# A fused Perceiver block on one core: which row groups the 32-row score products use, and how the queries are turned

## The chip, the cores and the metric

The kernel runs on one core of a Trainium2 chip. The metric is the device time of one execution in microseconds (us). Five engines work side by side, each on its own instruction stream and joined by semaphores: TensorE (PE, matrix products into PSUM), VectorE (DVE), ScalarE (ACT), GpSimd (POOL) and SyncE (SP), which here only issues DMAs.

## The reference

Two latent arrays of 128 x 256 (batch b = 0, 1) pass through six layers. The part that matters here is the fourth, a cross attention of 16 heads of 16 numbers over all 4096 context rows, with rounded queries, keys, values and weights:

```python
q = (x @ Wq + bq).reshape(1, B * N, H, hd)            # H = 16 heads, hd = 16
q = _fq_sym(q * scale, axis=-1)                       # rounded to 127 steps per query and head
attn = jax.nn.softmax(einsum('bhqd,bhkd->bhqk', q, k))
attn = _fq_unsigned(attn, axis=-1)                    # rounded to 255 steps of the row's maximum
out = einsum('bhqk,bhkd->bhqd', attn, v)
```

Since the weights are rounded against the maximum of their row, each row's maximum over 4096 scores has to be known before its exponentials are made. Ahead of this layer stand another cross attention (16 heads of 128), a mixing layer and a layer of 8 experts; behind it a small dilated attention and a feed-forward layer of 8-bit blocks.

## The kernel before

The first 462 us are the first cross attention with the layers of batch 0 up to the queries woven in; PE is busy without a break there. Then comes the stage that the change touches, `pe_attention` and its partners. It runs over 32 units u (a batch and a head, 128 queries by 4096 keys each), and each unit has four slots q of 1024 keys. In a slot

- PE makes the unit's *second* scores, two products of 512 keys (`pe_second`), into one of two pairs of PSUM banks; ACT makes their exponentials (L1888);
- PE makes two *first* scores (`pe_first`), 12 products ahead of the seconds, into one of three PSUM banks; DVE takes their maximum over 512 keys (L1895), and POOL makes the unit's bias out of eight such maxima (L2014 to L2021);
- in slots 0 and 1 PE multiplies the turned exponentials of unit u - 2 with the values: 16 products of 16 columns (`attend`, L1911). SP turns the exponentials by DMA (`sp_attention`, L1982);
- one piece of a *side* program (mixing, experts and queries of batch 1; output, dilated attention and feed-forward of batch 0) stands behind the first scores. `woven` gives each piece its slot. All side pieces share one half of a PSUM bank, so PE waits in the next slot (`pe_leave`) until a piece has been copied out.

Each engine executes in the order written. A score product has only 32 rows: four column groups of the keys lie on four groups of 32 partitions (`kT`), and the query's 16 numbers stand twice in each of the four (`qT`), since a key is held in two parts. `score_block(n)` says on which row group and in which columns block n (0 to 7) of a unit lies: blocks 0 to 7 are on row groups 0, 1, 2, 3, 0, 1, 2, 3. The second scores of slot q are blocks 2q and 2q + 1. The first scores of slot q are blocks 2q + 4 and 2q + 5 (modulo 8), and the `^ 2` in L1857 exchanges them with the pair that lies on the other two row groups.

The queries of a batch: DVE rounds them into `q_rows` (L1776, twice, for the two halves of a 32-row group), POOL copies them to the other three groups (L1817), and one DMA turns all 16 heads (`sp_queries`, L1824). For batch 1 this DMA stands on SP behind the turning of unit `QU_TURNED` = 12. The first score of batch 1 is made in slot 2 of unit 14 and waits for it. Tile names in the trace are those of the memory that is reused: `v_space` are the queries, `cT` the exponentials, `c_nat` the turned exponentials.

Of the kernel before, what the change touches and what calls it, by code (L numbers as in the profile page):

```python
# [57 lines left out]
QUARTERS = 4  # L58
QU_TURNED = 12

# [36 lines left out]
def steps(text):  # L97
# [13 lines left out]
EX_DVE = steps("logits best gap where where_f plus_one first second coef0 coef1 coef a0 a1 a2 a3 a4 a5 a6 a7 bias")  # L111
QU_PE = steps("xT q")
QU_ACT = steps("xT")
QU_DVE = steps("biased amax clamp inverse over up both0 both1")
AT_PE = steps("yT0 out0 yT1 out1")
# [25 lines left out]
    "prod7+add6 coefT+add7 bias add8"  # L141
QU_WOVEN = "norm xT q both+spread"
OUT_WOVEN = ("gather0 yT0 out0 added0", "gather1 yT1 out1 added1")
DIL_WOVEN = "norm apply own xT nat s0 s1+exp0 t0+exp1 t1+den pv"
FF_WOVEN = "norm applied units scaled round back pause aT g0 u0 g1+mid0 u1 g2+mid1 units0 u2+scaled0 g3+round0 u3+mid2 back0 mid3 mT0 "\
    "units1 scaled1 round1 back1 pause mT1 down"
QU_AT = dict(norm=(29, 1), apply=(29, 3), xT=(30, 1), q=(30, 3), both=(31, 0), spread=(31, 0))

# [64 lines left out]
class Tiles:  # L213


    def __init__(self, nc, stack):
# [18 lines left out]
        self.qT = upper[:, 0:UNITS * P].rearrange("p (b h c) -> p b h c", b=B, c=P)  # L235
        self.q_rows = upper[:, UNITS * P:2 * UNITS * P].rearrange("p (b h g r) -> p b h g r", b=B, h=H1, g=KG)
        self.v_int = space[:, 0:KT * D // 2].bitcast(FP16).rearrange("p (t d) -> p t d", d=D)
# [1306 lines left out]
def pe_mix(pe, m, x, s, b, room, at):  # L1544
# [3 lines left out]
    if b > 0:  # L1548
        pe.wait_ge(s["added"], UNITS)
        pe.wait_ge(s["qu_turned"], 16 * b)  # L1550
    pe.wait_ge(s["mix_in"], 16 * 7)
# [193 lines left out]
def dve_queries(dve, m, s, b, room, at):  # L1745
# [21 lines left out]
    dve.reciprocal(qi, qs).then_inc(sem, 1)  # L1767
    yield at["both"]
    dve.wait_ge(sem, QU_DVE["inverse"])
# [4 lines left out]
    dve.wait_ge(s["v_rounded_pool"], KT // 4)  # L1774
    for part in range(2):
        dve.tensor_scalar(m.q_rows[:, b, :, 0, part * HD1:(part + 1) * HD1], heads, ROUND, -ROUND, ALU.add,  # L1776
                          ALU.add).then_inc(sem, 1)


def pe_queries(pe, m, s, b, room, at):  # L1780
    sem = s[f"qu_pe{b}"]
    yield at["xT"]
    pe.wait_ge(s[f"ln{b}"], NORM_STEPS * NORM["attend"])
    pe_turn_batch(pe, m, m.xn[:, b, :], room[0]).then_inc(sem, 1)
    yield from pe_leave(pe, room, at["xT"], s[f"qu_act{b}"], QU_ACT["xT"])
    yield at["q"]
    pe.wait_ge(s[f"qu_act{b}"], QU_ACT["xT"])
    pe.wait_ge(s["wq1_in"], 32)
    pe_times(pe, m, b, m.wq1, room[1][:, 0:D]).then_inc(sem, 1)
    yield from pe_leave(pe, room, at["q"], s[f"qu_dve{b}"], QU_DVE["biased"])  # L1790


def act_queries(act, m, s, b, room, at):
    sem = s[f"qu_act{b}"]
    yield at["xT"]
    act.wait_ge(s[f"qu_pe{b}"], QU_PE["xT"])
    act_latents(act, m, b, room[0]).then_inc(sem, 1)


# [12 lines left out]
def pool_queries(pool, m, s, b, room, at):  # L1812
    yield at["norm"]
    pool_normed(pool, m, s, b, NORM["attend"], room, m.x_res[:, b, :], m.xn[:, b, :])
    yield at["spread"]
    pool.wait_ge(s[f"qu_dve{b}"], QU_DVE["both1"])
    pool.tensor_copy(m.q_rows[:, b, :, 1:KG, :], spread(m.q_rows[:, b, :, 0, :], 2, KG - 1)).then_inc(  # L1817
        s["qu_pool"], 1)


def sp_queries(sp, m, s, b):

    sp.wait_ge(s["qu_pool"], b + 1)
    sp.dma_start_transpose(m.qT[:, b], flat(m.q_rows[:, b])).then_inc(s["qu_turned"], 16)  # L1824

# [23 lines left out]
def pe_first(pe, m, s, n):  # L1849

    if n == 0:
        pe.wait_ge(s["exp"], UNITS)
    if n % (NB * H1) == 0:
        pe.wait_ge(s["qu_turned"], 16 * (n // (NB * H1) + 1))
    if n > 2:
        pe.wait_ge(s["q_max"], n - 2)
    pe_scores(pe, m, n // NB, m.bank(n % 3), n % NB ^ 2).then_inc(s["q_first"], 1)  # L1857

# [659 lines left out]
def perceiver(nc, t):  # L2518
    pe, act, dve, pool, sp = nc.tensor, nc.scalar, nc.vector, nc.gpsimd, nc.sync
    with ExitStack() as stack:  # L2520
# [28 lines left out]
        with ExitStack() as local:  # L2549
# [5 lines left out]
            queries = woven(QU_WOVEN, experts["add8"] + 1)  # L2555
            output = woven(OUT_WOVEN[0], queries["both"] + 1) | woven(OUT_WOVEN[1], NC * (H1 + 1) + 1)
            dilated = woven(DIL_WOVEN, output["added1"] + 1)
# [83 lines left out]
```

## Time and profile before

| | us |
|---|---|
| median of three runs | 698.59 (698.45 to 702.17) |
| profiled execution, its own time | 700.33 |
| span of that execution in the trace | 699.0 |
| PE busy | 659.5 (94%) |
| DVE busy | 573.9 (82%) |
| ACT busy | 413.6 (59%) |
| POOL busy | 389.1 (56%) |
| clock granted to TensorE, mean over the span | 0.873 of full |

The span is the time from the first to the last instruction in the trace. A product counts as busy from its start to its modelled end, also where it waits in the array, so the busy share of PE says little by itself; the granted clock (1.00 is 2.4 GHz, 0.50 is 1.2 GHz) has to be read beside it.

### The profile page before, as it was taken

To read this page: it belongs to the slowest core of one execution; us is meant where nothing else is said; L and a number is where in the kernel's file an instruction comes from. 1 tells how busy PE (TensorE), PEld (TensorE's weight loads), DVE (VectorE), ACT (ScalarE), POOL (GpSimd) and SP (SyncE) were. 2 spreads that over 40 slices of the span, in tenths; PEclk is the share of its full clock that TensorE was granted. 3 is DMA by queue.
4 is the path that set the end of the run, shared out by engine and by line. 5 is a ranking of instruction groups with operands and counts; after the bars stand their busy time and mean duration, and the time that the engine had idled before them with its cause. 6 is when DMAs were issued, how large, how long until landed. Compare 5 with 4: busy or idle time off the path is not lost. (4 is left out here: it accounts for less than half of the span.)

```text
span 699.0 us, 13832 instructions
## 1 busy us (share of the span) xinstructions
PE 659.5 (94%) x5080; PEld 400.2 (57%) x5080; DVE 573.9 (82%) x1029; ACT 413.6 (59%) x689; POOL 389.1 (56%) x500
## 2 busy tenths in 40 slices
PE   9899999999999999999999999888899699989996
PEld 7456766666666767767676667634354234333462
DVE  5998978887897797899898687987888697999555
ACT  5744454445444555647546345378889597799831
POOL 5878557585576636789963444555546333345401
PEclk9999999999999999999999999976568555555589
DMA  9565899656658599989867876679999699799900
GB/s 309 150 151 129 166 188 182 136 138 143 143 129 157 130 197 230 160 203 178 192 140 164 167 168 147 140 138 225 216 175 177 114 198 177 128 180 168 168 1 8
DMA packets 351219, 112.06 MB, mean 160 GB/s; under 512 B 317096, under 2 KB 347824, under 8 KB 351152
## 3 DMA queue, kind: packets, MB, share of 16 engines
q1 hardware_dynamic: 351152, 111.17, 78.1%
q8 instruction: 41, 0.67, 0.4%
q14 instruction: 26, 0.21, 0.1%
HBM read 31.97 MB, written 0.26 MB: 46 GB/s over the span
## 5 line engine op out<-in xcount | busy, mean ns | idle before, releaser
L1061 PE MATMUL psum<-c_nat,eT 128*128 128x256 f16 x1536 | 187.9, 273 | 1.5 <-ACT u_sb L1235 1.2
L1895 DVE TENSOR_REDUCE tops<-psum 128x1 f32<-128x512 f32 x256 | 160.2, 681 | 23.0 <-PE psum L1846 22.2
L1888 ACT ACTIVATE cT<-psum,bias,q_scale 128x1024 f16<-128x1024 f32 x128 | 153.2, 1202 | 27.1 <-PE psum L1846 25.6
L1033 PE MATMUL psum<-cT,qk 128*128 128x512 f16 x744 | 165.6, 379 | 0.1
L1061 PEld LDWEIGHTS psum<-c_nat,eT 128*128 128x128 f16 x1536 | 147.2, 98 | 24.5 <-issue 2.3
L1846 PE MATMUL psum<-kT,v_space 32*128 32x512 f16 x512 | 111.6, 556 | 14.3 <-DVE tops L1895 5.9
L1033 PEld LDWEIGHTS psum<-cT,qk 128*128 128x128 f16 x744 | 72.6, 98 | 82.3 <-issue 1.2
L1273 DVE TENSOR_REDUCE neg_max<-psum 128x1 f32<-128x2048 f32 x32 | 73.2, 2287 | 24.2 <-PE psum L1033 23.9
L1261 DVE TENSOR_TENSOR e_lo<-e_all,e_hi 128x2048 f16<-128x2048 f32 x32 | 87.8, 2744 | 0.0
L1204 ACT ACTIVATE e_all<-psum,neg_max 128x2048 f32<-128x2048 f32 x32 | 63.1, 1970 | 15.4 <-DVE neg_max L1275 15.4
L1846 PEld LDWEIGHTS psum<-kT,v_space 32*128 32x128 f16 x512 | 24.0, 97 | 77.6 <-DVE tops L1895 31.7
L859 ACT ACTIVATE qT<-psum 128x128 f32<-128x128 f32 x31 | 8.6, 279 | 99.8 <-PE psum L828 90.2
L777 POOL TENSOR_TENSOR xn<-k_int,k_scale 128x256 f32<-128x256 bf16 x32 | 23.7, 740 | 70.7 <-DVE k_int L1341 38.6
L1209 ACT CAST e_hi<-e_all 128x2048 f16<-128x2048 f32 x32 | 60.8, 1899 | 1.5 <-DMA eT<-e_hi 0.5
L2016 POOL TENSOR_SCALAR least<-least,tops 128x1 f32<-128x1 f32 x64 | 23.1, 360 | 51.7 <-DVE tops L1895 50.7
L1047 PE MATMUL psum<-wkv,cT 128*128 128x512 f16 x192 | 46.7, 379 | 2.5 <-DVE xn L1327 2.5
L1911 PEld LDWEIGHTS psum<-v_space,c_nat 128*128 128x128 f16 x1024 | 32.2, 103 | 28.9 <-issue 17.2
L778 POOL TENSOR_TENSOR k_parts<-k_int,k_scale 128x256 f16<-128x256 bf16 x32 | 46.9, 1464 | 0.0
L747 POOL TENSOR_TENSOR u_parts<-u_sb,u_parts 128x256 f16<-128x256 f32 x30 | 31.5, 1050 | 23.4 <-ACT u_parts L1240 23.3
L1911 PE MATMUL psum<-v_space,c_nat 128*128 128x16 f16 x1024 | 37.7, 174 | 3.6 <-DVE mid L2306 1.0
L750 POOL TENSOR_TENSOR wvo_parts<-wvo_h,wvo_parts 128x512 f16<-128x512 f32 x30 | 36.7, 1222 | 0.0
L2014 POOL TENSOR_SCALAR least<-tops 128x1 f32<-128x1 f32 x32 | 12.1, 379 | 43.1 <-DVE tops L1895 42.9
(283 smaller groups left out, 984.4 us busy)
## 6 DMA issues: line engine op xcount, KB each, us to landing
wvo_h<-in_L_xattn_Wv SPq DMA_DIRECT2D x30, 128.0 KB, 2.5
wvo_h<-in_L_xattn_Wo SPq DMA_DIRECT2D x30, 128.0 KB, 2.3
wqk_h<-in_L_xattn_Wq SPq DMA_DIRECT2D x28, 128.0 KB, 2.4
wqk_h<-in_wkT SPq DMA_DIRECT2D x28, 128.0 KB, 2.7
mx_land<-in_mx_weights SPq DMA_DIRECT2D x8, 384.0 KB, 4.1
v_space<-in_ctx SPq DMA_DIRECT2D x4, 512.0 KB, 5.6
cT<-in_ctx SPq DMA_DIRECT2D x2, 1024.0 KB, 9.0
c_nat<-in_expert_wT SPq DMA_DIRECT2D x2, 1024.0 KB, 6.7
```

Of the source, the lines that this page charges most:

```text
L778: pool.tensor_tensor(hi, ints, scale, ALU.mult).then_inc(s["k_cut"], 1)
L1033: ins = pe.matmul(s_ps[:, n * 512:(n + 1) * 512], c.qk[:, u % 2, q_part, k, :], m.cT[:, b, c_part, 4 * n:4 * n + 4, k, :], start=(k, q_par ...
L1047: ins = pe.matmul(kv_ps, m.cT[:, kt // KTB, c_part, kt % KTB, k, :], d.wkv[w_part][:, k, :], start=(k, w_part, c_part) == (0, 0, 0), stop= ...
L1061: ins = pe.matmul(u_ps, c.eT[:, v % 2, e_part, j, :], m.c_nat[:, v // H0, c_part, j, :], start=(j, e_part, c_part) == (0, 0, 0), stop=(j, ...
L1204: act.activation(c.e_all[:, :], s_ps, ACT.Exp, bias=c.neg_max[:, u % 2:u % 2 + 1], scale=1.0 / UP, accum_out=c.row_sum[:, u:u + 1]).then_i ...
L1209: act.copy(c.e_hi[:, :], c.e_all[:, :]).then_inc(s["e_hi"], 1)
L1261: dve.tensor_tensor(c.e_lo[:, :], c.e_all[:, :], c.e_hi[:, :], ALU.subtract).then_inc(s["e_lo"], 1)
L1273: dve.tensor_reduce(limit, s_ps, AX.X, ALU.max, negate=True).then_inc(s["max"], 1)
L1846: return pe.matmul(ps, m.qT[rows, u // H1, u % H1, :], m.kT[rows, u % H1, cols], start=True, stop=True)
L1888: act.activation(m.y[:, u % 2, q * CHUNK:(q + 1) * CHUNK], m.bank(second_place(u, q), 2), ACT.Exp, bias=m.bias[:, u:u + 1], scale=m.q_scal ...
L1895: dve.tensor_reduce(m.tops[:, n // NB, n % NB:n % NB + 1], m.bank(n % 3), AX.X, ALU.max, negate=True).then_inc(s["q_max"], 1)
L1911: ins = pe.matmul(m.bank(7)[:, h * HD1:(h + 1) * HD1], x.yT[:, z % 2, j, :], m.v_int[:, key_tile(j), h * HD1:(h + 1) * HD1], start=j == 0, ...
```

## The change

The first scores of a slot lose the `^ 2`: they now lie on the same two row groups as the second scores of that slot, and the first scores of one slot lie on other row groups than the second scores of the next.

Of each batch's queries the first four heads (`NEAR`) are rounded by DVE into all eight places of a row at once (128 x 512), turned by four PE transposes and copied out of PSUM by ACT (128 x 512). The other 12 heads take the way of before: DVE rounds them once, POOL copies them seven times, the DMA turns them, and the first score of head 4 waits for it. The diff does this for both batches (`dve_queries` and its partners serve batch 0 too). `QU_TURNED` goes from 12 to 13.

```diff
-QU_TURNED = 12
+QU_TURNED = 13
+NEAR = 4
-QU_WOVEN = "norm xT q both+spread"
+QU_WOVEN = "norm xT q whole qT+spread"
-QU_AT = dict(norm=(29, 1), apply=(29, 3), xT=(30, 1), q=(30, 3), both=(31, 0), spread=(31, 0))
+QU_AT = dict(norm=(29, 1), apply=(29, 3), xT=(30, 1), q=(30, 3), whole=(31, 0), qT=(31, 2), spread=(31, 0))
...
@@ dve_queries
-    for part in range(2):
-        dve.tensor_scalar(m.q_rows[:, b, :, 0, part * HD1:(part + 1) * HD1], heads, ROUND, -ROUND, ALU.add,
-                          ALU.add).then_inc(sem, 1)
+    dve.tensor_scalar(m.q_rows[:, b, 0:NEAR], spread(heads[:, 0:NEAR], 2, P // HD1), ROUND, -ROUND, ALU.add,
+                      ALU.add).then_inc(sem, 1)
+    dve.tensor_scalar(m.q_rows[:, b, NEAR:, 0, :], heads[:, NEAR:], ROUND, -ROUND, ALU.add, ALU.add).then_inc(sem, 1)
@@ pe_queries
+    yield at["qT"]
+    pe.wait_ge(s[f"qu_dve{b}"], QU_DVE["near"])
+    for h in range(NEAR):
+        ins = pe.transpose(room[2].bitcast(FP16)[:, h * P:(h + 1) * P], flat(m.q_rows[:, b, h]), m.ident_fp16[:, :])
+    ins.then_inc(sem, 1)
+    yield from pe_leave(pe, room, at["qT"], s[f"qu_act{b}"], QU_ACT["qT"])
@@ act_queries
+    yield at["qT"]
+    act.wait_ge(s[f"qu_pe{b}"], QU_PE["qT"])
+    act.copy(flat(m.qT[:, b, 0:NEAR]), room[2].bitcast(FP16)[:, 0:NEAR * P]).then_inc(sem, 1)
@@ pool_queries
-    pool.wait_ge(s[f"qu_dve{b}"], QU_DVE["both1"])
-    pool.tensor_copy(m.q_rows[:, b, :, 1:KG, :], spread(m.q_rows[:, b, :, 0, :], 2, KG - 1)).then_inc(
+    pool.wait_ge(s[f"qu_dve{b}"], QU_DVE["far"])
+    pool.tensor_copy(m.q_rows[:, b, NEAR:, 1:, :], spread(m.q_rows[:, b, NEAR:, 0, :], 2, P // HD1 - 1)).then_inc(
@@ sp_queries
-    sp.dma_start_transpose(m.qT[:, b], flat(m.q_rows[:, b])).then_inc(s["qu_turned"], 16)
+    sp.dma_start_transpose(m.qT[:, b, NEAR:], flat(m.q_rows[:, b, NEAR:])).then_inc(s["qu_turned"], 16)
@@ pe_first
-    if n % (NB * H1) == 0:
-        pe.wait_ge(s["qu_turned"], 16 * (n // (NB * H1) + 1))
+    b, h = divmod(n // NB, H1)
+    if n % NB == 0 and h == 0:
+        pe.wait_ge(s[f"qu_act{b}"], QU_ACT["qT"])
+    if n % NB == 0 and h == NEAR:
+        pe.wait_ge(s["qu_turned"], 16 * (b + 1))
     if n > 2:
         pe.wait_ge(s["q_max"], n - 2)
-    pe_scores(pe, m, n // NB, m.bank(n % 3), n % NB ^ 2).then_inc(s["q_first"], 1)
+    pe_scores(pe, m, n // NB, m.bank(n % 3), n % NB).then_inc(s["q_first"], 1)
```

The exchange of row groups leaves the order of the instructions as it is; the turning of the queries does not. On PE, around slot 2 of unit 14, where the first score of batch 1 stands, the rows of before are (L1911 values of unit 12, L1846 scores, L2077 and L2083 the output layer of batch 0, first half):

```order
L1911 MATMUL psum<-v_space,c_nat 128x16 x15
L1846 MATMUL psum<-kT,v_space 128x512 [waits q_exp]
L1846 MATMUL psum<-kT,v_space 128x512
L1846 MATMUL psum<-kT,v_space 128x512 [waits q_max,qu_turned]
L1846 MATMUL psum<-kT,v_space 128x512 [waits q_max]
L2077 MATMUL psum<-ident,att 128x128 [waits at_dve0]
L1846 MATMUL psum<-kT,v_space 128x512 [waits q_exp]
```

and the rows of the same place in the changed kernel (L1795 the transposes, L1856 scores, L2090 what was L2077):

```order
L1924 MATMUL psum<-v_space,c_nat 128x16 x15
L1795 MATMUL psum<-ident_fp,v_space 128x128 [waits qu_dve1]
L1795 MATMUL psum<-ident_fp,v_space 128x128 x3
L1856 MATMUL psum<-kT,v_space 128x512 [waits q_exp]
L1856 MATMUL psum<-kT,v_space 128x512
L1856 MATMUL psum<-kT,v_space 128x512 [waits q_max,qu_act1]
L1856 MATMUL psum<-kT,v_space 128x512 [waits q_max]
L1856 MATMUL psum<-kT,v_space 128x512 [waits q_exp,qu_act1]
L1856 MATMUL psum<-kT,v_space 128x512
L1856 MATMUL psum<-kT,v_space 128x512 [waits q_max] x2
L2090 MATMUL psum<-ident,att 128x128 [waits at_dve0]
```

Four transposes have come in ahead of the slot, the first score now waits for ACT (`qu_act1`) in place of the DMA (`qu_turned`), and the output piece stands a slot later. For batch 0, in the first stage, the transposes come in between products of the value pass (L1061 before, L1062 now; L1096 and L1097 are the output product of that stage). Before:

```order
L1086 MATMUL psum<-uT_parts,wvo_parts 128x128 x5
L1061 MATMUL psum<-c_nat,eT 128x256 x24
L1096 MATMUL psum<-wvo_parts,oT_parts 128x256 [waits oT_lo,oT_out]
L1096 MATMUL psum<-wvo_parts,oT_parts 128x256 x2
L1061 MATMUL psum<-c_nat,eT 128x256 x12
```

and now:

```order
L1087 MATMUL psum<-uT_parts,wvo_parts 128x128 x5
L1062 MATMUL psum<-c_nat,eT 128x256 x12
L1795 MATMUL psum<-ident_fp,v_space 128x128 [waits qu_dve0]
L1795 MATMUL psum<-ident_fp,v_space 128x128 x3
L1062 MATMUL psum<-c_nat,eT 128x256 x12
L1097 MATMUL psum<-wvo_parts,oT_parts 128x256 [waits oT_lo,oT_out]
L1097 MATMUL psum<-wvo_parts,oT_parts 128x256 x2
```

The run of 24 value products has been split in two, with the transposes and their wait for DVE in between.

## Rows read from the trace of the kernel before

**Rows 1.** The page: granted clock in tenths, in 40 slices of 17.5 us.

```profile
PEclk9999999999999999999999999976568555555589
```

**Rows 2.** Windows: PE, PEld, DVE, ACT, POOL busy, granted clock, DMA share, GB/s.

```profile
463.00:668.00 205.00, 182.71 (x1659) 81.81 (x1658) 167.52 (x316) 168.83 (x299) 91.32 (x212) 0.57 0.96 173
...
503.00:506.50 3.50, 3.41 (x21) 0.77 (x18) 3.46 (x8) 3.50 (x7) 3.08 (x7) 0.50 1.27 175
...
518.00:535.00 17.00, 14.98 (x173) 8.76 (x172) 13.86 (x23) 16.43 (x31) 9.10 (x21) 0.99 0.85 148
541.00:545.00 4.00, 4.00 (x17) 1.50 (x15) 2.54 (x6) 2.13 (x4) 0.98 (x4) 0.50 0.31 58
548.50:668.00 119.50, 106.08 (x981) 46.05 (x979) 96.87 (x185) 95.23 (x168) 45.01 (x112) 0.50 0.96 165
```

**Rows 3.** Groups by line and form, 460 to 675 us: busy, mean ns, idle before.

```profile
L1888 ACT ACTIVATE cT<-psum,bias,q_scale 128x1024 f16<-128x1024 f32 x125 | 149.6, 1202 | 22.8 <-PE psum L1846 21.3 <-DMA c_nat<-cT 0.5 <-issue 0.5
L1895 DVE TENSOR_REDUCE tops<-psum 128x1 f32<-128x512 f32 x238 | 148.9, 681 | 20.8 <-PE psum L1846 20.0
L1846 PE MATMUL psum<-kT,v_space 32*128 32x512 f16 x485 | 106.9, 566 | 14.2 <-DVE tops L1895 5.9 <-DMA v_space<-v_space 4.4 <-ACT cT L1888 3.1
L1911 PE MATMUL psum<-v_space,c_nat 128*128 128x16 f16 x1024 | 37.7, 174 | 3.6 <-DVE mid L2306 1.0 <-DMA c_nat<-cT 0.9 <-ACT taken L1731 0.5
```

**Rows 4.** Timeline of units without side work, half clock: start, duration.

```profile
557.60 8.66 DVE L1895 TENSOR_REDUCE tops<-psum 128x1 f32<-128x512 f32 x14 [0.63 <-PE psum L1846]
...
563.10 0.74 PE L1846 MATMUL psum<-kT,v_space 32*128 32x512 f16 x4
...
563.76 0.59 PE L1911 MATMUL psum<-v_space,c_nat 128*128 128x16 f16 x16
...
564.29 2.04 PE L1846 MATMUL psum<-kT,v_space 32*128 32x512 f16 x8
```

**Rows 5.** Timeline of four scores between side pieces, half clock, first and last.

```profile
471.23 0.64 PE L1846 MATMUL psum<-kT,v_space 32*128 32x512 f16 x4
...
625.51 0.66 PE L1846 MATMUL psum<-kT,v_space 32*128 32x512 f16 x4
```

**Rows 6.** Timeline of expert slots, at half clock (514 to 517) and full (523 to 525).

```profile
514.02 1.20 ACT L1888 ACTIVATE cT<-psum,bias,q_scale 128x1024 f16<-128x1024 f32 x1 [0.76 <-PE psum L1846]
...
514.49 2.05 PE L507 MATMUL psum<-expert_wT,xnT 128*128 128x256 f32 x4
...
517.12 1.20 ACT L1888 ACTIVATE cT<-psum,bias,q_scale 128x1024 f16<-128x1024 f32 x1
...
523.64 1.20 ACT L1888 ACTIVATE cT<-psum,bias,q_scale 128x1024 f16<-128x1024 f32 x1
...
525.33 1.20 ACT L1888 ACTIVATE cT<-psum,bias,q_scale 128x1024 f16<-128x1024 f32 x1
525.49 1.13 PE L507 MATMUL psum<-expert_wT,xnT 128*128 128x256 f32 x4 [0.24 <-ACT taken L1731]
```

**Rows 7.** Timeline of the queries of batch 1, 546 to 555 us.

```profile
546.86 1.46 POOL L1817 COPY v_space<-v_space 128x1536 f16<-128x1536 f16 x1 [0.23 <-DVE v_space L1776]
548.35 1.76 SPq L1824 DMA_TRANSPOSE v_space<-v_space  x1
548.88 0.61 PE L1846 MATMUL psum<-kT,v_space 32*128 32x512 f16 x2
553.84 0.60 PE L1846 MATMUL psum<-kT,v_space 32*128 32x512 f16 x2 [4.35 <-DMA v_space<-v_space]
```

**Rows 8.** Groups: the nearest to the new transposes and their copy.

```profile
L2465 PE MATMUL psum<-ident,mid_q 128*128 128x128 bf16 x8 | 1.2, 302 | 0.0
...
L2497 ACT COPY midT<-psum 128x512 bf16<-128x512 bf16 x2 | 1.1, 572 | 0.0
```

**Rows 9.** Timeline around the queries of batch 0, first stage.

```profile
434.89 0.49 DVE L1776 TENSOR_SCALAR v_space<-xn 128x256 f16<-128x256 f32 x2
...
438.79 0.60 PE L1061 MATMUL psum<-c_nat,eT 128*128 128x256 f16 x4 [1.16 <-ACT u_sb L1235]
```

More of the change, by code:

```diff
@@ L111 @@
 EX_DVE = steps("logits best gap where where_f plus_one first second coef0 coef1 coef a0 a1 a2 a3 a4 a5 a6 a7 bias")
-QU_PE = steps("xT q")
-QU_ACT = steps("xT")
-QU_DVE = steps("biased amax clamp inverse over up both0 both1")
+QU_PE = steps("xT q qT")
+QU_ACT = steps("xT qT")
+QU_DVE = steps("biased amax clamp inverse over up near far")
 AT_PE = steps("yT0 out0 yT1 out1")
@@ L235, in __init__ @@
         self.qT = upper[:, 0:UNITS * P].rearrange("p (b h c) -> p b h c", b=B, c=P)
-        self.q_rows = upper[:, UNITS * P:2 * UNITS * P].rearrange("p (b h g r) -> p b h g r", b=B, h=H1, g=KG)
+        self.q_rows = upper[:, UNITS * P:2 * UNITS * P].rearrange("p (b h r d) -> p b h r d", b=B, h=H1, d=HD1)
         self.v_int = space[:, 0:KT * D // 2].bitcast(FP16).rearrange("p (t d) -> p t d", d=D)
@@ L1549, in pe_mix @@
         pe.wait_ge(s["added"], UNITS)
-        pe.wait_ge(s["qu_turned"], 16 * b)
+        pe.wait_ge(s[f"qu_act{b - 1}"], QU_ACT["qT"])
     pe.wait_ge(s["mix_in"], 16 * 7)
@@ L1767, in dve_queries @@
     dve.reciprocal(qi, qs).then_inc(sem, 1)
-    yield at["both"]
+    yield at["whole"]
     dve.wait_ge(sem, QU_DVE["inverse"])
@@ L2555, in perceiver @@
             queries = woven(QU_WOVEN, experts["add8"] + 1)
-            output = woven(OUT_WOVEN[0], queries["both"] + 1) | woven(OUT_WOVEN[1], NC * (H1 + 1) + 1)
+            output = woven(OUT_WOVEN[0], queries["qT"] + 1) | woven(OUT_WOVEN[1], NC * (H1 + 1) + 1)
             dilated = woven(DIL_WOVEN, output["added1"] + 1)
```

## The prediction

> **What bounds the kernel now.** I read the granted clock over the whole span first [rows 1]. TensorE has its full clock up to slice 26 (about 460 us) and mostly half of it from there to about 668 us; that is the stage the change touches. The windows say how much [rows 2]: from 463 to 668 us, 205 us in all, PE is busy for 182.7, DVE for 167.5 and ACT for 168.8, at a mean clock of 0.57. The groups say what the stage must cost at least [rows 3]. An exponential of 1024 keys takes ACT 1.20 us, and 124 of them are left, 149 us. DVE takes 14 maxima in 8.66 us [rows 4], 0.62 each, two in a slot: 1.24. So a slot cannot go below 1.20 to 1.24 us, and 124 slots make about 150 of the 205. The other 55 are slots stretched by something else. ACT has waited 21.3 us and DVE 20.0 for scores, and PE only 5.9 and 3.1 for DVE and ACT [rows 3]: where the stage is slow, PE is what is late.
>
> Two kinds of slot show why. In a unit without side work [rows 4] four scores start at 563.10 and span 0.74; since one score alone lasts 0.60, the last of them started 0.14 after the first, and the four run side by side. The values follow at 563.76, the next scores at 564.29: a slot of 1.19, just what ACT needs, with nothing to spare on PE at half clock. In an expert slot [rows 6] PE sets the pace. At half clock four fp32 products take 2.05 and the exponentials before and behind stand 3.10 apart (514.02 to 517.12); at full clock they take 1.13 and the exponentials are 1.69 apart (523.64 to 525.33). Lastly PE stands idle 4.35 us at 553.84 for the DMA that turns batch 1's queries [rows 7].
>
> **The change, part by part.**
>
> *Queries of batch 1.* The 4.35 us go. PE gets four transposes ahead of the slot, 0.6 us by the nearest rows (eight take 1.2 [rows 8]). ACT gets a copy of 128 x 512 between two exponentials, 0.57 by the same form in bf16 [rows 8], and the first score of the batch waits for it. The bounds are -4.35 (both hidden) and 4.35 - 0.6 - 0.57 - 0.4 for the hand-overs, -2.8. I take -3.6, because the second scores of the slot need not wait for the copy. POOL's copy and the DMA for the other 12 heads are late without harm: they are needed four units (some 25 us) later, and took 1.46 from 546.86 and 5.5 from 548.35 to 553.84. SP waits for POOL's copy ahead of turning unit 14's exponentials instead of unit 13's; these are needed two units after they are made, so a microsecond or two is covered there. If it were not, values, scores and exponentials would all stand behind that wait.
>
> *Queries of batch 0.* In the first stage the same transposes stand between value products, and wait for DVE. DVE is done with the present rounding at 435.4 [rows 9]. PE has 1.16 us of idle time ahead of 438.79, for ACT's `u_sb` [rows 9], which covers its own delay. But ACT has one copy more, 0.57, ahead of that same `u_sb`. So +0.6, between 0 and +1.2.
>
> *Row groups.* The first scores of a slot cannot start with the second ones any longer; they start one pass later. A pass I put at 512 columns by 1.2 GHz, 0.43 us (an estimate; [rows 4] bound it at 0.52, from the start of the last score at 563.24 to the values at 563.76), at 2.4 GHz 0.21. Where does this show? I went through the stage slot by slot in the timeline. In 15 slots at half clock all four scores start within 0.06 us and a side piece comes right behind (the first at 471.23, the last at 625.51 [rows 5]), in 5 more at full clock. Each is on PE's path: 15 x 0.43 + 5 x 0.21 = 7.5 us. In the slots with values the last first score now starts 0.14 after the second ones and would start 0.43 after: +0.29 on 1.19, twice a unit. Were it all on the path, it would be 60 x 0.29 = 17.5 us. But slots 2 and 3 of a unit need two passes, 0.86, of 1.2, and there the new order lets the next slot's second scores start beside the first ones, which it now holds up. ACT has two pairs of banks and DVE three banks of stock. So most is caught up; I take 2.5 of 0 to 17.5. Where a first score waits for DVE anyway for more than 0.43 us nothing is lost at all. Sum: +10, between +7.5 and +25, at the clock of before.
>
> Here the Trainium skill speaks against the change. The rows have four scores starting together and ending together [rows 5]: 0.64 us for four where one takes 0.60. "TensorE: Matmul & The Clock Gate", Part 3, says that products of 32 rows on different row groups run at once, four of them 3.07 times as fast as one by one, and recommends just that. The trace agrees. By that rule alone the change takes away half of this gain, and the sum is the +10 above.
>
> *The clock.* What can pay for it is the clock. Side pieces on PE are 182.7 - 106.9 - 37.7 = 38 us of the stage [rows 2, 3]. About 8 lie in the stretch that has the full clock already (518 to 535), so 30 run at 1.2 GHz. At 2.4 GHz they would take 15 less (2.05 against 1.13 [rows 6] is nearly half), the extra passes 3 less, the values about 2: -20 if the whole stage had the full clock. What did PE do before the clock rose? From 541 to 545 it was busy 4.00 of 4.00 us and the clock was full from 545 on; in the long half-clock stretch from 548.5 to 668 it was busy 106 of 119.5 [rows 2]. With two passes in every slot PE has fewer pauses; it stays at work longer for the same scores. I take two thirds of the 20: -13.5, between 0 and -20. Against it stands 503 to 506.5, nearly only scores: PE was busy 3.41 of 3.50 and the clock stayed at half [rows 2].
>
> "TensorE: Matmul & The Clock Gate", Part 1, says that the clock follows how busy PE has lately been. By that rule two passes bring a higher clock than one; the rise at 545 agrees, the stretch at 503 does not clearly.
>
> Sum: -3.6 + 0.6 + 10 - 13.5 = -6.5 us. The profiled execution took 700.33 us (span 699.0), so 693.8; the median of the runs, 698.59, is 1.7 lower, and I give the prediction on that scale: 692.
>
> **The rivals.**
>
> *A, forecast: the clock rises in the side-work stretches.* 683 to 695, with the sum's terms at -20 or -9 for the clock. Chance 0.45.
>
> *B, slower: the second pass is paid, the clock stays.* Place: the 20 slots with side pieces and the value slots; price +10, less 3.0 for the queries: 705.6, up to 712 with more of the value slots. It decides as soon as the clock gives back less than 7 us. For it: the stretch at 503, and that of a product's 128 rows only 64 are at work in either pass. Against it: the rise after 541. Chance 0.27.
>
> *B', slower still: the full-clock stretch from 518 to 535 is lost too.* It came after expert products; with passes of fewer rows between them it may not come. Seven expert slots there would take 2.05 for 1.13, +6.5 us: 712, up to 716. Chance 0.10.
>
> *C: the row groups hardly matter.* The first scores wait for DVE in most slots, so that the second pass costs little, or the clock just pays for it; the queries' 3.0 us remain: 695.6, between 694 and 699. For it: only 20 of 119 slots are of the kind that surely pays. Chance 0.18.
>
> **How the numbers follow.** The time is A's. The range, 683 to 713, leaves out A's lower end, where the whole stage has the full clock (together with the queries' best case, some 0.05), and B's and B''s upper ends (0.12). About 0.5% (3.5 us) is what a measurement of this kernel tells from no change. Faster by more than that is A nearly whole and the lower third of C, 0.48; within it the rest of C and a sliver of A and B, 0.16; slower B and B', 0.36.
>
> **What the profile after would show.** The queries: no wait for the DMA before the first score of batch 1, and the longest wait of PE there under 1 us. The row groups: in slots at half clock the first scores start 0.43 behind the second ones where they started within 0.06, and end as much later. The clock: from 463 to 668 us a mean above 0.57, 0.75 or more if A holds as forecast, and expert slots of 1.9 instead of 3.1 us. B shows the same clock and 20 slots longer by 0.43. What would make the prediction wrong: a clock that stays at half through 590 to 660; a clock that is full while DVE and ACT, at 1.20 to 1.24 a slot, take back what PE gains (then A ends at 695); or DVE running dry in the value slots, which the wait of the maxima for scores, 20.0 us before, would show.

## The result

The changed kernel takes 711.40 us (median of 4 executions, 709.89 to 712.41) where the kernel before takes 699.01 beside it: a ratio of 1.0158, 95% interval 1.0141 to 1.0175. It is 12.4 us slower where I had forecast 692.0. The profiled execution took 709.89 us, its span is 708.6.

**The clock.** The page of the kernel after, PE's busy tenths and its granted clock in the same 40 slices (17.7 us each), to be held against [rows 1]:

```profile
PE   8899999999999999999999999989999999999897
PEclk9999999999999999999999999965577555555599
```

From slice 27 (478 us) on PE is at work nine tenths or more of every slice until 655 us, and the clock is mostly half, as before. The windows of the kernel after, over the stage and over its parts, columns as in [rows 2]:

```profile
463.00:676.00 213.00, 202.60 (x1611) 83.27 (x1612) 166.67 (x312) 170.89 (x297) 91.37 (x212) 0.55 0.91 166
...
522.80:539.90 17.10, 16.71 (x168) 8.54 (x166) 13.32 (x22) 15.68 (x30) 8.92 (x19) 1.00 0.75 134
539.90:676.40 136.50, 129.32 (x1034) 51.34 (x1031) 107.73 (x206) 108.01 (x185) 52.65 (x126) 0.50 0.88 154
```

The stage grew from 205 us to 213 at the same work of DVE and ACT. PE's work grew from 182.7 to 202.6, 95% of the stage, and the mean clock did not rise from 0.57 but fell to 0.55. From 539.9 us to the end of the stage there is not one stretch at full clock; before, there was one from 545 to 548.5. The stretch of the experts still has it, five microseconds later (522.8 to 539.9 where it was 518 to 535).

**The groups** of the kernel after, 460 to 685 us, answering to [rows 3] (busy us, mean ns of one, idle time ahead of it and what ended it):

```profile
L1901 ACT ACTIVATE cT<-psum,bias,q_scale 128x1024 f16<-128x1024 f32 x125 | 149.8, 1202 | 29.7 <-PE psum L1856 28.4
L1908 DVE TENSOR_REDUCE tops<-psum 128x1 f32<-128x512 f32 x237 | 149.2, 682 | 32.0 <-PE psum L1856 31.5
L1856 PE MATMUL psum<-kT,v_space 32*128 32x512 f16 x485 | 129.8, 579 | 9.4 <-DVE tops L1908 7.9 <-ACT cT L1901 0.7
```

The same 485 scores keep PE busy for 129.8 us instead of 106.9, though one lasts hardly longer (579 ns, 566 before): what is gone is their overlap. ACT now waits 28.4 us for scores (21.3 before) and DVE 31.5 (20.0). The wait for the DMA, 4.4 us in [rows 3], is gone.

**One slot.** The timeline of the kernel after, a slot with values and no side piece at half clock (start, duration), against [rows 4]:

```profile
619.15 1.03 PE L1856 MATMUL psum<-kT,v_space 32*128 32x512 f16 x4
...
619.80 1.20 ACT L1901 ACTIVATE cT<-psum,bias,q_scale 128x1024 f16<-128x1024 f32 x1 [1.21 <-PE psum L1856]
...
620.12 0.59 PE L1924 MATMUL psum<-v_space,c_nat 128*128 128x16 f16 x16
...
620.64 1.11 PE L1856 MATMUL psum<-kT,v_space 32*128 32x512 f16 x6
...
621.29 1.20 ACT L1901 ACTIVATE cT<-psum,bias,q_scale 128x1024 f16<-128x1024 f32 x1 [0.20 <-PE psum L1856]
```

Four scores span 1.03 us instead of 0.64 to 0.74. From their start to the values it is now 0.97 (0.66 before), from the values to the next scores 0.52 (0.53 before). That is 1.49 on PE against 1.19, and ACT, which needs 1.20, waits 0.20 for its scores. What the second pass adds ahead of the values, 0.30, is not hidden in this slot: the distance between its exponentials (619.80 to 621.29) grows by all of it.

**The queries.** The timeline of the kernel after where batch 1's queries are turned, against [rows 7]:

```profile
555.70 0.59 PE L1795 MATMUL psum<-ident_fp,v_space 128*128 128x128 f16 x4
...
556.22 1.85 PE L1856 MATMUL psum<-kT,v_space 32*128 32x512 f16 x7
...
556.32 0.58 ACT L1807 COPY v_space<-psum 128x512 f16<-128x512 f16 x1 [0.78 <-PE psum L1795]
...
556.87 1.20 ACT L1901 ACTIVATE cT<-psum,bias,q_scale 128x1024 f16<-128x1024 f32 x1
```

Four transposes in 0.59 us and a copy of 0.58, and PE goes on with scores at once. This part does what it was to do.

### The profile page after: what moved, and what is told of

Same layout as the page of the kernel before. It is cut to its first block, busy times and chain, and to the rows that moved or that the text cites. A ratio compares the mean times of both kernels' runs of the same rounds, so it can differ in the third digit from the quotient of the medians.

```text
span 708.6 us, 13854 instructions
## 1 busy us (share of the span) xinstructions
PE 681.0 (96%) x5088; PEld 402.9 (57%) x5088; DVE 575.2 (81%) x1029; ACT 417.4 (59%) x691; POOL 388.7 (55%) x500
## 4 chain that ended last, share of the span: by engine, by line
PE 79%; DVE 14%; issue 3%; ACT 3%; POOL 1%; DMA 0%; DVEq 0%; ACTq 0%; POOLq 0%
PE psum L1062 20%; PE psum L1034 20%; PE psum L1856 13%; PE psum L1048 5%; PE psum L508 4%; PE psum L1924 4%; DVE tops L1908 3%; DVE neg_max L1274 2%; PE psum L1087 1%; PE psum L1097 1%; PE psum L829 1%; PE psum L847 1%; DVE e_lo L1262 1%; ACT cT L1901 1%; PE psum L2096 1%
## 5 line engine op out<-in xcount | busy, mean ns | idle before, releaser
L1062 PE MATMUL psum<-c_nat,eT 128*128 128x256 f16 x1536 | 188.1, 273 | 1.0 <-ACT u_sb L1236 1.0
L1062 PEld LDWEIGHTS psum<-c_nat,eT 128*128 128x128 f16 x1536 | 147.2, 98 | 24.0 <-issue 1.7
L1856 PE MATMUL psum<-kT,v_space 32*128 32x512 f16 x512 | 134.1, 568 | 9.5 <-DVE tops L1908 7.9
L1856 PEld LDWEIGHTS psum<-kT,v_space 32*128 32x128 f16 x512 | 27.5, 100 | 77.7 <-DVE tops L1908 45.4
L748 POOL TENSOR_TENSOR u_parts<-u_sb,u_parts 128x256 f16<-128x256 f32 x30 | 31.5, 1050 | 23.4 <-ACT u_parts L1241 23.3
```

What stands on the lines that cost most here:

```text
L1062: ins = pe.matmul(u_ps, c.eT[:, v % 2, e_part, j, :], m.c_nat[:, v // H0, c_part, j, :], start=(j, e_part, c_part) == (0, 0, 0), stop=(j, ...
L1856: return pe.matmul(ps, m.qT[rows, u // H1, u % H1, :], m.kT[rows, u % H1, cols], start=True, stop=True)
```

## The experiments

Each "before" below is the kernel before in executions on the same chip (699.9 to 700.6 us in these). Where I give sums by kind of slot, a slot is the distance from one exponential's start to the next in the profiled execution, from unit 1 on, and I sorted the slots by whether PE has values in them and whether it has a side piece.

### The two parts apart: `turn_only` and `pairs_only`

`turn_only` is the changed kernel with the exchange put back, `pairs_only` the kernel before without it.

```diff
-    pe_scores(pe, m, n // NB, m.bank(n % 3), n % NB).then_inc(s["q_first"], 1)
+    pe_scores(pe, m, n // NB, m.bank(n % 3), n % NB ^ 2).then_inc(s["q_first"], 1)
```

> The changed kernel with the exchange of row groups put back: four row groups at a time, only the queries are turned in the new way. Theory 1: 3 us under the kernel before (695 to 697), the wait of 4.35 us gone and about 1 us paid for the copies. Theory 2: as slow as the changed kernel, 708 to 712.

> The kernel before with the exchange of row groups taken out and nothing else. Theory 1 (the second pass of the scores is paid in full in the slots with values, where PE had nothing to spare at half clock, and the clock does not rise): the value slots go from 1.19 to 1.49 us, some 50 of them, 15 us, and the side slots add 0.2 to 0.43 each; 714 to 718 us, slower than the changed kernel by what the turning of the queries gains. Theory 2 (the loss of the changed kernel comes from the new way of turning the queries and the later side pieces): within 2 us of the kernel before. Granted clock from 463 us on: 0.53 to 0.57 by theory 1.

`turn_only` took 698.65 us, a ratio of 0.9982 (0.9968 to 0.9995). `pairs_only` took 714.14, a ratio of 1.0210 (1.0176 to 1.0243). The windows over the stage, first of `turn_only`, then of `pairs_only`:

```profile
463.00:662.00 199.00, 179.34 (x1591) 78.16 (x1589) 165.06 (x312) 168.19 (x296) 91.94 (x213) 0.57 0.99 178
```

```profile
463.00:682.00 219.00, 205.40 (x1587) 83.59 (x1585) 166.12 (x312) 170.16 (x295) 91.90 (x213) 0.54 0.90 162
```

The whole loss is the exchange's. With it PE has 179 us to do at a mean clock of 0.57, without it 203 to 205 at 0.54 to 0.55. Sorted by kind, the 13.6 us between `turn_only`'s stage (198.4) and the changed kernel's (212.0) lie here:

```
kind of slot                 slots   turn_only   after    more
values, no side piece          41       59.3      66.1    +6.8
values and side piece          19       39.9      44.1    +4.3
side piece, no values          29       56.9      59.8    +2.9
neither                        34       42.3      42.0    -0.3
```

Value slots pay 11 of the 13.6. The slots with nothing but scores pay nothing, as the prediction had it: two passes fit into ACT's 1.20. Of the 41 slots with values alone, 24 pay more than 0.1 us. In unit 16, at half clock and without side pieces, slot 0 goes from 1.32 to 1.70 and slot 1 from 1.20 to 1.49, while slots 2 and 3 stay at 1.18 to 1.20. Slot 0 of units 10 and 11, at full clock, pays nothing, nor do the value slots of unit 5, at half clock.

### Which slots' scores: `pairs_values` and `pairs_rest`

The kernel before with the exchange taken out in half of the slots only: those with values (slots 0 and 1 of a unit), or the others. The line of `pairs_values`; `pairs_rest` has `<` for `>=`:

```diff
-    pe_scores(pe, m, n // NB, m.bank(n % 3), n % NB ^ 2).then_inc(s["q_first"], 1)
+    pe_scores(pe, m, n // NB, m.bank(n % 3), n % NB if n % NB >= NB // 2 else n % NB ^ 2).then_inc(s["q_first"], 1)
```

> The kernel before, with the exchange taken out only for first scores made in slots 0 and 1 of a unit, where the values stand. If the cost sits in the slots with values (theory 1): nearly all of the cost of the row groups, 10 to 14 us. If it sits in the side pieces, which stand in slots 1 to 3 alike: about half of it, 6 to 8 us.

> The kernel before, with the exchange taken out only for first scores made in slots 2 and 3 of a unit, which have no values. Theory 1: the spare 0.33 us of these slots takes it up where no side piece stands; 2 to 5 us slower than the kernel before. If the cost sits in the side pieces: 6 to 8 us.

Neither gave a single level of time. `pairs_values` took 707.17 to 708.24 in four executions and 714.92 in the fifth, the profiled one (ratio 1.0111, 1.0080 to 1.0142); `pairs_rest` took 715.38, 715.58 and 715.88, and 705.75 once (1.0176, 1.0116 to 1.0235). The window of `pairs_rest` says what the higher level is:

```profile
465.70:684.10 218.40, 205.94 (x1651) 87.72 (x1652) 166.56 (x312) 167.77 (x294) 89.75 (x208) 0.50 0.87 160
```

This execution has the half clock for all of the stage, without a break. Its units 9, 10 and 11, those of the experts, take 11.1, 10.3 and 8.7 us; before they take 8.7, 6.4 and 6.0. That is 9.0 us, about the distance between the two levels (9.7 here). In the profiled execution of `pairs_values` the same three units take 10.8, 10.2 and 8.8. So two things add up. Half of the second passes cost 6 to 8 us at the clock of before. On top, the stretch of the experts misses its full clock in some executions, for 9 us. The medians and ratios can't be compared with what was expected, as the two runs differ mostly in how often the second thing happened. At the lower level the slots with values cost 7.8 us (four executions) and the others 5.7 (one execution only). Neither is what theory 1 wanted (10 to 14, and 2 to 5); they lie close to the 6 to 8 each of its rival. The table above puts the lost time mostly into the slots with values; how much of it is made by the scores of the slots before them is not shown.

### Holding the clock with idle products: `turn_idle128`, `turn_idle32`, `turn_idle_light`

If the clock followed how busy PE is, or how many rows are at work, more work should hold it. These are `turn_only` with products whose result nobody reads, ahead of the first scores, into the bank that the first score then overwrites. In `turn_idle128` they are of 128 rows, one each in slots 0 and 1 and two in slots 2 and 3; in `turn_idle_light` one in every slot; in `turn_idle32` two on 32 rows, in series, for each one of `turn_idle128`.

```diff
+    if n >= AHEAD + NB and (n % 2 == 0 or n % NB < NB // 2):
+        pe.matmul(m.bank(n % 3), m.ident_fp16[0:128, :], m.kT[0:128, 0, 0:BLK], start=True, stop=True)
     pe_scores(pe, m, n // NB, m.bank(n % 3), n % NB ^ 2).then_inc(s["q_first"], 1)
```

> The queries turned in the new way, four row groups at a time, and ahead of first scores an idle product of 128 rows x 512 columns into the same PSUM bank, which the score then overwrites: one in slots 0 and 1, two in slots 2 and 3. It computes nothing that is used. Theory R (the clock follows how much of the array is at work, so that two passes over 64 rows do not count for more than one over 128): the clock stays full, or nearly, from 463 to 660 us; side slots at the 1.69 of the full clock; 680 to 692 us. Theory T (the clock follows the time PE is at work, whatever the rows; the changed kernel just stayed under what is wanted): also full here, the same time. The pair with 32 rows, next, tells them apart. If the clock stays at half in both, neither holds, and the idle products cost 0.43 each: 720 or more.

> The same, with two idle products of 32 rows x 512 columns in series, on the row group of the first score, in the place of each one of 128 rows. PE is at work as long as with the idle products of 128 rows (the first of the two runs beside the second scores), but with a quarter of the rows. Theory R: the clock falls to half at about 463 us and stays there, the extra passes are paid at 0.43 us: 715 to 760. Theory T: the clock as in the run with 128 rows, and about its time.

> As the run with idle products of 128 rows, but one in every slot only. Theory R: somewhat less work on the array; if the clock holds, some microseconds faster than with one and a half, since PE has little to spare in value slots even at full clock (0.21 + 0.21 + 0.1 + 0.42 + 0.1 and 0.21 for the score behind, 1.25 of 1.20); 678 to 690. If it doesn't hold in the clean units, 690 to 705.

`turn_idle128` took 803.93 and 803.98 us in two executions (ratio 1.148, 1.1458 to 1.1502) and 821.48 and 824.34 in two others; the profiled one is that of 821.48. `turn_idle32` took 741.23 (1.0574, 1.0534 to 1.0614) and `turn_idle_light` 775.09 (1.1043, 1.0985 to 1.1101). The windows over the stage, or most of it, in the same order:

```profile
463.00:750.00 287.00, 286.67 (x1544) 91.83 (x1544) 157.41 (x278) 154.18 (x259) 81.19 (x191) 0.54 0.58 109
```

```profile
463.00:690.00 227.00, 224.03 (x1865) 98.74 (x1860) 166.71 (x306) 165.33 (x281) 89.72 (x208) 0.60 0.82 150
```

```profile
463.00:720.00 257.00, 256.13 (x1555) 86.68 (x1553) 160.46 (x294) 162.17 (x271) 84.54 (x197) 0.50 0.68 127
```

PE is busy for 286.67 of 287 us in `turn_idle128`, and the clock is full only until 487.1 us and half from there to the end of the stage. (The two shorter executions, without a profile of their stages, have a mean clock of 0.84 over the whole span against 0.817 in this one.) The products of 128 rows did worst, and those of 32 rows, a quarter of the rows for twice the time, had the most stretches at full clock. Both theories fell here in the form in which they were put, the one on rows at work and the one on time at work: up to two added products a slot, of either kind, did not hold the clock. What is common to the three and to the changed kernel is that products on 32 rows still stand in every slot.

### One batch's queries: `turn_b1`

`turn_only` with batch 0's queries left to the DMA, batch 1's turned on PE (`NEARS = (0, NEAR)` in place of `NEAR` for both).

> The queries of batch 1 turned in the new way, those of batch 0 by the DMA as before, four row groups at a time. The prediction's step on batch 0 (one ACT copy of 0.57 us ahead of the values' evacuation, +0.6): 0.3 to 0.9 us faster than with both batches turned on TensorE (698.65), 698.0. Rival: batch 0's part is hidden, no difference.

It took 697.38 us, a ratio of 0.9959 (0.9945 to 0.9973), the shortest time of all runs that compute the reference's values, 1.3 us under `turn_only`. The first exponential of unit 1 starts at 462.2 us in it as in the kernel before (462.1), and at 462.95 in `turn_only`: batch 0's turning costs 0.7 us ahead of the stage.

### Room in the value slots: `four_half_values` and `pairs_half_values`

The kernel before and `pairs_only`, both with every second value product left out, so that half of the value product is missing from the output.

```diff
-        for j in range(half * KT // NH, (half + 1) * KT // NH):
+        for j in range(half * KT // NH, (half + 1) * KT // NH, 2):
```

> The kernel before, but with every second of the 32 value products of a unit left out (8 instead of 16 in a value slot; the output lacks those keys). It is the base for the run beside it. A value slot has about 0.25 us more room on TensorE at half clock. Since ACT's 1.20 us set the clean slots already, theory P (TensorE's room in the value slots) expects little here: only the slots in which values stand beside side pieces get shorter, 691 to 697 us, clean value slots still 1.19 to 1.20.

> The kernel before with the score products two at a time (the exchange taken out, as in pairs_only), and with every second value product left out as in the run beside it. Theory P: most of the loss comes from the value slots, where two passes of scores plus the values need more than the 1.20 us of an exponential at half clock (1.49 measured). With half of the values gone these slots fit again (1.20 to 1.25), and what is left of the difference to four_half_values are the side slots, 4 to 7 us, instead of the 14.1 us between pairs_only and the kernel before. Rival Q (the loss comes from the order of the scores: DVE gets its first scores a pass later and its chain of three banks passes the delay on, whatever TensorE has to spare): the difference stays 11 to 15 us and the clean value slots stay 0.2 us or more above 1.20.

They took 695.56 us (0.9934, 0.9912 to 0.9955) and 710.65 (1.0169, 1.0101 to 1.0237; single executions 706.41, 706.88, 714.41, 715.69). By the totals theory P fails: the difference is 15.1 us on the medians and 11.6 between the spans of the profiled executions, not 4 to 7. Two of the four executions of `pairs_half_values` are at the higher level of the runs above; the two others, 706.4 and 706.9, are 11.1 above `four_half_values`. By the slot the theory nearly holds. The timeline of `pairs_half_values` in the slot of unit 23 shown above for the changed kernel, two exponentials:

```profile
619.39 1.20 ACT L1888 ACTIVATE cT<-psum,bias,q_scale 128x1024 f16<-128x1024 f32 x1 [0.99 <-PE psum L1846]
...
620.67 1.20 ACT L1888 ACTIVATE cT<-psum,bias,q_scale 128x1024 f16<-128x1024 f32 x1
```

They stand 1.28 apart, not 1.49, just above the 1.20 to 1.25 that theory P wanted. Eight value products fewer are 0.21 us fewer, and the slot gave back exactly these, since PE sets it: 1.07 for two passes with the changes around them, plus the values. Rival Q, by which the delay comes through DVE's chain and not from PE's room, would have left the slot at 1.40 or more. Over the 43 value slots without side pieces the loss falls from 7.4 us (`before` to `pairs_only`) to 4.0. It does not vanish: two passes and half of the values still need more than 1.20 at half clock. What I had too low were the slots with side pieces, 47 of them: 7.1 us even here, 11.1 with all the values, in the profiled executions.

### No products on 32 rows: `whole_rows`

`turn_only`, with every score of the stage contracted over all 128 rows. Four passes instead of one, and sums over the keys' four groups, so the output is not the reference's.

```diff
-    rows, cols = slice(group * DW, (group + 1) * DW), slice(column * BLK, (column + 1) * BLK)
+    rows, cols = slice(0, P), slice(column * BLK, (column + 1) * BLK)
```

> turn_only with every score product of the stage contracted over all 128 rows instead of 32 (it sums four heads' worth of keys, so the output is not the reference's). No product on 32 rows is left in the stage; four scores now need four passes one behind the other. Theory M: the clock stays down because of the products on 32 rows, or of the changes between them and products on 128 rows. Then the stage runs at the full clock for most of its length (mean above 0.85), four passes of 0.21 and the values take about 1.1 us, a slot stays at 1.20 and the whole takes 675 to 700 us. Rival N: the clock stays at half in this stage whatever rows are at work. Then a slot needs four passes of 0.43 and 0.42 of values, 2.1 us with values and 1.7 without, the side slots 0.9 more than before, and the whole takes 780 to 830 us with TensorE busy for over 98% of it and a mean clock of 0.50 to 0.60.

It took 689.98 us, a ratio of 0.9850 (0.9833 to 0.9867). The page, and windows over the stage and over two stretches of it:

```profile
PE   8899999999999999999999999999889889988887
PEclk9999999999999999999999999999999999999999
```

```profile
463.00:654.00 191.00, 170.61 (x1591) 87.31 (x1590) 164.10 (x312) 168.13 (x296) 91.92 (x213) 0.98 1.03 184
...
492.00:495.70 3.70, 2.32 (x38) 1.33 (x38) 2.89 (x5) 2.73 (x6) 2.11 (x5) 1.00 1.05 230
560.00:564.00 4.00, 1.75 (x23) 0.85 (x22) 1.91 (x4) 1.75 (x5) 1.32 (x4) 0.99 1.25 162
```

What theory M expected came true, with nearly its numbers. PE is less busy than in the changed kernel (89% of the stage, 95% there) and has the full clock for 96% of it. The rest are two stretches at half clock, 495.7 to 499.1 and 564.0 to 567.4, and ahead of each PE had paused: it was busy for 2.32 of 3.70 us and for 1.75 of 4.00. The run changes two things at once, though. No product on 32 rows is left, and four passes over all 128 rows stand where one stood; it can't tell which of the two holds the clock. The same slot again, in `whole_rows`:

```profile
605.82 0.59 PE L1856 MATMUL psum<-kT,v_space 128*128 128x512 f16 x2
606.02 1.20 ACT L1901 ACTIVATE cT<-psum,bias,q_scale 128x1024 f16<-128x1024 f32 x1 [0.72 <-PE psum L1856]
606.25 0.55 PE L1924 MATMUL psum<-v_space,c_nat 128*128 128x16 f16 x16
606.65 1.02 PE L1856 MATMUL psum<-kT,v_space 128*128 128x512 f16 x4
...
607.28 1.21 ACT L1901 ACTIVATE cT<-psum,bias,q_scale 128x1024 f16<-128x1024 f32 x1
```

1.26 from exponential to exponential, four passes and all. The side slots gain more than the value slots lose: slot 1 of unit 3, with values and a side piece of four fp32 products, takes 2.21 where the changed kernel takes 3.40.

### The same with the reference's values: `pad_rows`

To keep the sums right, POOL writes the queries of a unit four times, each with zeros outside one row group, two units ahead. Units 0 to 2 and 16, 17, whose queries come too late for that, keep their products on 32 rows. The base is `turn_b1`.

```diff
+    pool.tensor_tensor(m.q_pad[:, u % PADS], spread(m.qT[:, b, h, :], 1, KG), spread(m.own[:, :], 2, P),
+                       ALU.mult).then_inc(s["constants"], 1)
...
+    if u in PADDED:
+        return pe.matmul(ps, m.q_pad[:, u % PADS, group, :], m.kT[:, u % H1, cols], start=True, stop=True)
```

> turn_b1 with the scores of 27 of the 32 heads' units contracted over all 128 rows, as in whole_rows, and with the reference's values this time: POOL writes for each of these units the queries four times, once for each row group, with zeros in the other rows (a product of 128 x 512 with a mask, one a unit, written two units ahead into four tiles). Units 0 to 2 and 16, 17 keep their products on 32 rows. Theory M (products on 32 rows keep the clock down): full clock in most of the stage except around units 16 and 17, and 688 to 694 us, that is whole_rows less the 1.3 us of batch 0's queries plus a little for the five units. Against it stands POOL: a product with 256 elements a row took it 0.8 to 1.5 us in this program, so one of 512 takes 1.6 to 3 us, on top of about 3.2 us a unit of 6. If POOL's biases come late for the exponentials, ACT waits for POOL and it takes 697 to 710 us although the clock is full.

It took 698.52 us, a ratio of 0.9978 (0.9963 to 0.9993): no better than `turn_only`, 1.1 us behind `turn_b1`. The page, the window over the stage, POOL's product, and its neighbours in two places:

```profile
PEclk9999999999999999999999999997999958999999
```

```profile
463.00:663.00 200.00, 178.03 (x1588) 88.45 (x1588) 167.26 (x313) 168.79 (x296) 120.19 (x240) 0.91 0.97 177
```

```profile
L1881 POOL TENSOR_TENSOR q_pad<-v_space,own_rows x27: 1040/1041/1042, 463.1 to 646.7; 128x512 f16<-128x512 f16 x27
```

```profile
581.22 1.04 POOL L1881 TENSOR_TENSOR q_pad<-v_space,own_rows 128x512 f16<-128x512 f16 x1
583.32 0.29 DVE L2172 TENSOR_SCALAR parity<-sets,rstd 128x2 f32<-128x2 f32 x1 [0.99 <-POOL rstd L462]
584.90 0.39 PE L1889 MATMUL psum<-kT,q_pad 128*128 128x512 f16 x1 [1.29 <-DVE tops L1944]
...
603.28 1.04 POOL L1881 TENSOR_TENSOR q_pad<-v_space,own_rows 128x512 f16<-128x512 f16 x1
603.38 1.22 DVE L2202 TENSOR_TENSOR x_res<-x_res,mine 128x256 f32<-128x256 f32 x1
605.25 0.39 PE L1889 MATMUL psum<-kT,q_pad 128*128 128x512 f16 x1 [1.25 <-DVE tops L1944]
```

The clock came back in a kernel with true scores, 0.91 against 0.57. What spoiled the time are stretches at half clock, most of which `whole_rows` does not have: 467.5 to 477.7 in units 1 and 2, 556.2 to 563.0 and 566.5 to 576.7 around units 16 and 17, and two short ones later (586.9 to 590.4, 607.4 to 610.8). With four passes a slot at half clock is dear. Unit 2 takes 8.7 us here and 6.6 in `whole_rows`, unit 19, in which the stretch from 586.9 lies, 9.3 and 7.3. The seven units with such a stretch (1, 2, 15, 16, 17, 19 and 22) take 9.8 us more than there, and the stage in all 9.1.

POOL has a part in it, though not the expected one: ACT's idle time is put down to scores, not to biases. POOL's product takes 1.04 us, less than I feared, but something waits behind it. At 581.22 it stands ahead of POOL's `rstd` (a step of a norm in the side program); DVE waits 0.99 for that, its maxima come late, and PE stands idle 1.29 us until a bank is free. At 603.28 it runs beside a DVE addition of 128 x 256 that takes 1.22 us here and 0.43 in `turn_b1` and `whole_rows`, and PE stands idle 1.25. These two chains are read from the trace; no run takes POOL's product away. In the 4 us ahead of each of the two late falls of the clock (586.9 and 607.4) PE was busy for 2.50 and 2.51. A pause does not always bring a fall: PE stood idle from 503.6 to 505.5 for a DMA, and the clock stayed full.

## Why the prediction was wrong

The time lies inside the stated range of 683 to 713, near its slow end, which was there for the rivals; the forecast was 6.6 us faster and it came out 12.4 slower.

**The clock, the step that failed.** "What can pay for it is the clock", -13.5 us of 0 to -20. Measured it is nothing: the mean went from 0.57 to 0.55, and the long half-clock stretch ends no earlier. I read from [rows 2] that PE was busy 4.00 of 4.00 us before the clock rose at 545 and 106 of 119.5 where it stayed down, and took the busy share for the cause. The runs take that apart: 95% busy at 0.55 (after), 99.9% at 0.54 (`turn_idle128`), 99.7% at 0.50 (`turn_idle_light`), but 89% at 0.98 once no product on 32 rows is left (`whole_rows`). The stretch at 503 to 506.5, scores alone, busy 3.41 of 3.50 and at half clock, stood in the same rows and said it; I gave it to the rival. "TensorE: Matmul & The Clock Gate", Part 1, in the Trainium skill has the clock follow how busy PE has been; the runs with packed scores disagree as long as busy means what the profile's busy rows show, while the falls in `whole_rows` and the late ones in `pad_rows`, each behind a pause of PE, agree. What the runs show in place of my step: with scores on 32 rows in every slot a busier PE got between 0.50 and 0.60 of the clock, at most 0.03 more than before (`turn_idle32`, busy 99%), and with four full passes in their place it got nearly all of it. Why is open. It may be the three idle row groups, the changes between them and products on 128 rows, or the number of full passes. Products on 32 rows alone don't explain it: the kernel before has the full clock from 518 to 535 with 47 of them at work, and PE busy for 14.98 of 17.00 us. Against the rows alone speaks `turn_idle_light`, with more 128-row products than `turn_only` and less clock. For the changes speaks only that each leaves a gap of about 0.1 us (a slot's scores need 1.07 of the 1.49, the rest being twice the 0.21 that eight value products take, while the two passes by my estimate are 0.86); that is argued, not shown. "TensorEngine Tiling (Array Packing)", Key Properties, in the Trainium skill says that changing the tiling mode drains the TensorE; the 0.21 us left over in the slot agree with that.

**The row groups: right in kind, too small, and in other slots.** +10, measured +13.6 in the stage (`turn_only` to after) and 13.8 on the medians, each against its own before (+12.4 and -1.4). The 20 slots with a side piece that I had counted for 7.5 have no values in them. They all lie in the row of the table that pays 2.9 in all; they pay 2.7 of it, and the five at full clock pay nothing. The value slots pay 11.0 (6.8 + 4.3) where I took 2.5 of 17.5, because "most is caught up" by ACT's two and DVE's three banks. The size in one slot was about right, 0.29 expected, 0.30 measured in slot 1 and 0.38 in slot 0 of unit 16, and ACT's 1.20 in the slots behind leaves no room to catch up. The largest sum that came back is 0.79 in a slot of unit 7, in which `turn_only` waits for a DMA. It is not the whole 17.5 because 17 of the 41 slots with values alone pay 0.1 or less, among them those at full clock. `pairs_half_values` shows that it is PE's room that is short. That the sum of the two terms was off by no more than 3.6 is in part luck: one was too high, the other too low.

**The queries: right for each batch, a little too good together.** Batch 1: -3.6 (-4.35 to -2.8) predicted, -3.2 measured (`turn_b1`, -1.9 to -3.9 by its interval). Batch 0: +0.6 predicted, +0.7 in the profile, and 1.8 by the medians against their own befores. Together -3.0 predicted, -1.4 measured (-0.3 to -2.2); the interval leaves out -3.0, and what takes the rest is not shown.

**The rivals.** It went by B: second pass paid, clock as before, 705.6 "up to 712 with more of the value slots". It had 0.27 where the forecast had 0.45. B' (the experts' full clock lost, 6.5 us for seven slots) is real in the profiled executions of `pairs_values` and `pairs_rest`, for 9 us, and by their times in two of `pairs_half_values`; in the changed kernel's profiled one the stretch only came 5 us late. Without the clock term the same sum gives 707.3 on the profiled execution's scale, and with the measured 13.6 for the row groups instead of 10, 710.9; it was 709.9.

**What the profile was to show.** No DMA wait: yes. First scores 0.43 behind the second: yes, four span 1.03 for 0.64. Mean clock of 0.75: no. The 20 slots longer by 0.43 that B named: no, 2.7 us in all. DVE's wait for scores, named as what would make the forecast wrong: yes, 20.0 to 31.5.

## What to carry to other kernels

Don't book a gain from TensorE's clock on the grounds that PE will be busier: look in the trace at which products run in the stretches at either level, and try the kernel once with the suspected kind of product gone. A stage paced by an engine with a fixed step, here ACT with 1.20 us, has room only in the slots where PE is below that step. A pass added where PE is already at it was paid here and not caught up. Four small products side by side on the four row groups are worth their saved passes at half clock (some 14 us here). The same number of products in full passes, at full clock, took 8.7 us less still, but without the reference's values; the version that has them ended where the packed one did. So compare packed and unpacked forms by the whole stage and not by the product, and count what the other engines have to prepare.

## What was not expected of the hardware

- PE at work 99.7% of 257 us, with an added product on all 128 rows in every slot, at a granted clock of 0.50 throughout (profiled execution of `turn_idle_light`). Without the added products and with all scores on 128 rows: PE at work 89%, clock 0.98 (`whole_rows`).
- In `whole_rows` and `pad_rows` the clock falls to half for 3.4 us also where all scores have 128 rows, at 495.7 and 564.0, and at 586.9 and 607.4. Each time PE had just paused: it was busy for 1.75 to 2.51 of the 3.7 to 4.0 us before.
- The same program takes one of two times, 706 to 708 or 714 to 716 us, as the stretch of the experts gets the full clock or not (`pairs_values`, `pairs_rest`, and by its times `pairs_half_values`).
- A product of 128 x 512 in fp16 with a broadcast mask takes POOL 1.04 us, and a DVE addition of 128 x 256 in fp32 beside it took 1.22 us where it takes 0.43 in the other runs (one case, `pad_rows`).
